# A decoder layer with 160 experts: a first page per expert with units of two pages behind it, in place of one list of pages

## The chip, the cores and the metric

The kernel runs on one core of a Trainium2 chip. The metric is device time in microseconds (us) from the start of the program to its end. The kernel before took 1077.58 us, the median of three runs (1075.34 to 1080.33).

The engines are named as in the profile: PE is TensorE, PEld its weight loads, DVE is VectorE, ACT is ScalarE, POOL is GpSimd and SP is SyncE, which issues most of the DMAs. Every engine works through its own list of instructions, and semaphores set the order between them.

## The reference

One decoder layer in float32, for 4 sequences of 512 tokens with 256 numbers each, and a context of the same shape:

```python
x = layernorm(x + self_attention(x))        # 16 heads of 16
x = layernorm(x + cross_attention(x, ctx))  # softmax over Sim = x.w1 + ctx.w2 + (x*w3).ctx + b,
                                            # then [x, h, x*h, x*hc] @ W_qv + b_qv
x = layernorm(experts(x))                   # no residual: routed + shared expert

probs = sigmoid(x @ router_w.T + expert_bias)            # 2048 tokens x 160 experts
top_w, top_idx = top_k(probs, 8)
top_w = 2.5 * top_w / (sum(top_w) + 1e-9)
routed[t] = sum over the 8: top_w * (silu(x[t] @ w_gate[e].T) @ w_down[e].T)
shared[t] = silu(x[t] @ w_gate_shared.T) @ w_down_shared.T
```

An expert has 128 inner units, so the weights of one are 256 KB. The 2048 tokens make 16,384 routed rows. Which experts they go to follows from the inputs: for these inputs 131 of the 160 experts have at least one row, the rows fill 220 pages of 128 when each expert has its own pages, and the rows beyond each expert's first 128 fill 52 units of 256.

## The kernel before

The kernel runs five stages one after the other.

`project` (L64) makes queries, keys and values for all heads and stores them to memory. POOL sets constant tiles meanwhile, among them `fill`, a row of 258 zeros with a far destination.

`attend` (L232) takes four heads of one batch per step, 16 steps. A step scores (L321), takes row maxima on DVE (L436), scores again with the maxima subtracted (L343), exponentiates on ACT (L413) and weighs the values (L357). In each step SP issues seven loads for the next step, a store, the transfer of the row of maxima into the queries (L297), and then three DMAs that write `fill` over six pages each into the row pool in memory (L303), 48 in all. The pool has to be full of empty rows before a routed row is written to it. `prefetch` then loads the constants of the next stage.

`mix` (L546) does the rest up to the routing, one batch per step, with the steps 1 and 2 in a loop of the engines. A step joins three parts: cross attention of batch n (the row maxima are L1121, the attended sums L790, the products L1183), the routing of batch n-1, and the start of batch n+1 (`measure_heads`, `use_x1`). DVE's order is written out by hand. For the routing it chooses the top eight (`choose`, L993), TensorE counts by matmuls with a matrix of ones how many rows of each expert lie before each token (`rank`), and DVE turns these counts into pages: `count_rows` (L1024), `need_pages`, `new_pages`, `current_pages`, `choose_pages`, `page_experts` (L1039 to L1077). Every expert takes a new page from one common list whenever its last is full, and `page_experts` notes the owner of each page in a table. Per tile of 128 tokens, `weights` (L1104) picks the eight probabilities in the order of the places, by eight comparisons over 160 experts, and `tails` (L1108) writes weight, destination and place. ACT copies each token eight times into `rows` (`copy_rows`, L908). POOL then dispatches a tile: eight indirect DMAs (L1510), each writing 128 rows of 258 numbers to their places in the pool. Of the last batch, one tile is dispatched in this stage and three in the next.

`experts` (L1218) works through the pages in rounds of 16. The table of owners goes through memory (L1257), because SP reads it into its registers.

```python
            for k in range(RING):
                step(At(0, k, RING))
            with eng.Fori(0, POOL_PAGES // ROUND - 1) as i:
                with eng.If(i < more):
                    for k in range(RING, 2 * RING):
                        step(At(i, k, RING))
```

SP loads 256 KB of weights per page (L1285) and the rows of four pages at a time (L1263). PE turns the page (L1305), multiplies by the gate (L1315) and by the down weights (L1323); DVE copies the turned page (L1342) and, per four pages, the weights and destinations (`e_tail`, L1337); ACT applies silu (L1354) and the weight (L1362). POOL sends each page's 128 rows by one indirect DMA to `contributions` (L1376), where each row has its own place; rows that are empty carry a destination out of bounds. A slot of 16 is used again a round later, so DVE (L1337) and ACT wait for the send of the same slot one round before. With 220 pages, 14 rounds run, 224 pages.

`combine` (L1404) adds the eight contributions of each token to the shared expert's and normalizes.

Of the kernel before, what the change touches and what calls it, by code (L numbers as in the profile page):

```python
# [29 lines left out]
P = 128  # L30
# [11 lines left out]
PAGES = (TOKENS * TOP_K + EXPERTS * (P - 1)) // P  # L42
ROUND = 16
POOL_PAGES = -(-PAGES // ROUND) * ROUND
MORE_AT = 3 * P
W_COL, DST_COL = D, D + 1
ROW = D + 2
FILL_PAGES = 6
FILLS = POOL_PAGES // FILL_PAGES
NOWHERE = 1 << 20  # L50
FAR = float(1 << 17)
LN_EPS = 1e-5
# [11 lines left out]
def project(nc, xt, wq, wk, wv, kaux, Q, K, zero, fill, qd, kd, vd):  # L64


    with ExitStack() as ctx:
# [43 lines left out]
        @block.gpsimd  # L111
        def _(pool_eng):

            nc.gpsimd.memset(V[:], 1.0).then_inc(v_ones, 1)
            nc.gpsimd.memset(fill[:], 0.0).then_inc(fill_zero, 1)
            pool_eng.wait_ge(fill_zero, 1)
            nc.gpsimd.memset(fill[:, DST_COL:DST_COL + 1].bitcast(I32), NOWHERE).then_inc(fill_zero, 1)
            pool_eng.wait_ge(fill_zero, 2)
            nc.gpsimd.memset(Q[KP:KR].bitcast(F32), 0.0).then_inc(fill_zero, 1)
            pool_eng.wait_ge(fill_zero, 3)  # L120
            nc.gpsimd.memset(zero[:], 0.0).then_inc(fill_zero, 1)
            pool_eng.wait_ge(fill_zero, 4)
# [109 lines left out]
def attend(nc, ident_d, Q, K, zero, qd, kd, vd, od, fill, pool, pool_filled, prefetch):  # L232
# [7 lines left out]
    with ExitStack() as ctx:  # L240
# [23 lines left out]
        def _(sp):  # L264
# [18 lines left out]
            def step(at):  # L283
# [159 lines left out]
class Order:  # L443
# [3 lines left out]
    def __init__(self, eng, sem, base, per):  # L447
        self.eng, self.sem, self.base, self.per, self.n = eng, sem, base, per, 0
# [5 lines left out]
    def sync(self, but=0):  # L454
        self.eng.wait_ge(self.sem, self.base + (self.n - but))
# [8 lines left out]
    def close(self):  # L464
        assert self.n == self.per, f"{self.n} instructions in order, not {self.per}"

START_ORDERED, ONE_ORDERED, TWO_ORDERED = 28, 56, 97
LN_ORDERED = 2 * TT + 1 + 4 + 3 * 3 + 1  # L470
# [41 lines left out]
CONSTS = {"ident": P, "below": P, "expert": EXPERTS, "page": 3, "slot": TOP_K * TT}  # L512
# [33 lines left out]
def mix(nc, inputs, x, ctx_t, ctx_r, od, rows, place, dispatch, last_sent, pool_filled, x2d, pages_d, spent):  # L546
# [8 lines left out]
    with ExitStack() as ctx:  # L555
# [8 lines left out]
        ones32, ones_row = sb("m_ones32", [P, P]), sb("m_ones640", [P, TT * EXPERTS])  # L564
        O = sb("m_o", [P, TT, D])
        OT = sb("m_ot", [P, DC, S])
        X1, X1b, X2 = (sb(f"m_{n}", [P, TT, D]) for n in ("x1", "x1b", "x2"))
# [9 lines left out]
        junk1, junk = sb("m_junk1", [P, D]), sb("m_junk", [P, TT, EXPERTS])  # L577
        rt = lambda n, d=F32: sb(f"m_{n}", [P, TT, EXPERTS], d)
        lg, pr, rep, need, q, keep, nq, late, key = (rt(n) for n in ("lg", "prob", "rep", "need", "q", "keep", "nq", "late", "key"))
        prw = rt("prob_weights")  # L580
        mask, ri, ni = rt("mask", BF16), rt("ri", I32), rt("ni", I32)
        top, k8, w8 = (sb(f"m_{n}", [P, TT, TOP_K]) for n in ("top", "k8", "w8"))
        tsum = sb("m_tsum", [P, TT])
        count, total = sb("m_count", [P, EXPERTS]), sb("m_total", [P, 1])
        npages, cur = sb("m_npages", [P, TT + 1, EXPERTS], I32), sb("m_cur", [P, TT + 1, EXPERTS])
        slots = sb("m_slots", [P, TT, TOP_K])
        et, ptab, ptab_i = sb("m_page_expert", [P, 3]), sb("m_ptab", [P, 3]), sb("m_ptab_i", [P, 4], I32)
        last_page = sb("m_last_page", [P, 1], I32)
# [10 lines left out]
        routed, lg_done, pr_made, pr_copied, mask_done, ranked, ranks_read = (sem(f"m_{n}") for n in ("routed", "lg_done", "pr_made", "pr_copied", "mask_done", "ranked", "ranks_read"))  # L599
        rows_copied, rows_done, sent, x2_stored, table_done = (sem(f"m_{n}") for n in ("rows_copied", "rows_done", "sent", "x2_stored", "table_done"))  # L600
# [3 lines left out]
        all_sent, all_stored, table_out = sem("m_all_sent"), sem("m_all_stored"), sem("m_table_out")  # L604
# [4 lines left out]
        def run(eng, start, step):  # L609
            start(0)  # L610
            step(0, True, False, True)
            with eng.Fori(1, B - 1) as n:
                step(n, True, True, True)
            step(B - 1, True, True, False)
            step(B, False, True, False)

        @block.sync
        def _(sp):
            def load_o(b):
                sp.dma_start(O[:], od[bass.ds(b, 1)].rearrange("a p t d -> (a p) t d")).then_inc(o_in, 16)  # L620
# [3 lines left out]
            def load_a(b):  # L624

                sp.wait_ge(o_turned, b)
                load_o(b)
                sp.wait_ge(projected, TT * b)
                sp.dma_start(X[:], x[bass.ds(b, 1)].rearrange("a p t d -> (a p) t d")).then_inc(x_in, 16)

            def load_b(b):

                sp.wait_ge(similar, TT * b)
                sp.dma_start(CT[:], ctx_t[bass.ds(b, 1)].rearrange("a p c q -> (a p) c q")).then_inc(ct_in, 16)
                sp.wait_ge(hq_made, DC * b)
                sp.dma_start(CR[:], ctx_r[bass.ds(b, 1)].rearrange("a p t d -> (a p) t d")).then_inc(cr_in, 16)

            def store(b):

                sp.wait_ge(shared_added, b + 1)  # L640
                sp.dma_start(x2d[bass.ds(b, 1)].rearrange("a p t d -> (a p) t d"), XS[:]).then_inc(x2_stored, 16)
                sp.wait_ge(x2_stored, b * 16 + 16)
                sp.sem_inc(all_stored, 1)

            sp.sem_inc(all_stored, 1)
            load_a(1)
            with sp.Fori(0, B - 2) as n:
# [6 lines left out]
            sp.wait_ge(table_done, 3)  # L654
            sp.dma_start(pages_d.rearrange("c p -> p c"), ptab_i[:], allow_slow_non_contiguous=True).then_inc(table_out, 16)
            sp.wait_ge(table_out, 16)

        @block.gpsimd
        def _(pool_eng):
# [3 lines left out]
            pool_eng.sem_inc(all_sent, 1)  # L663
            pool_eng.wait_ge(pool_filled, FILLS * 16)
            with pool_eng.Fori(0, B - 1) as b:
                for t in range(TT):
                    pool_eng.wait_ge(rows_done, b * TT + (t + 1))

                    pool_eng.sem_inc(dispatching, 1)
                    dispatch(t, sent)  # L670
                pool_eng.wait_ge(sent, (b + 1) * (16 * TT * TOP_K))
                pool_eng.sem_inc(all_sent, 1)

            pool_eng.wait_ge(rows_done, (B - 1) * TT + 1)
            pool_eng.sem_inc(dispatching, 1)
            dispatch(0, last_sent)

        @block.tensor
        def _(pe):
# [34 lines left out]
            def rank(m_done):  # L714
# [4 lines left out]
                before, upto = two(0), two(2)  # L719
                for t in range(TT):  # L720
                    for s in range(t):
                        nc.tensor.matmul(before[:, t, 0:EXPERTS], ones[:], mask[:, s], start=s == 0, stop=False)
                        nc.tensor.matmul(upto[:, t, 0:EXPERTS], ones[:], mask[:, s], start=s == 0, stop=False)
                    nc.tensor.matmul(before[:, t, 0:EXPERTS], below[:], mask[:, t], start=t == 0, stop=True)
                    last = nc.tensor.matmul(upto[:, t, 0:EXPERTS], ones[:], mask[:, t], start=t == 0, stop=True)
# [15 lines left out]
            def step(n, part_b, part_c, part_a):  # L741
                tile = lambda t: n * TT + (t + 1)
                if not part_b:
                    share(n)
                    rank(n)
                    return
# [826 lines left out]
```

## Time and profile before

| what | value |
| --- | --- |
| median of three runs | 1077.58 us (1075.34 to 1080.33) |
| the profiled execution's own time | 1076.51 us |
| its span | 1074.6 us |
| PE busy | 804.2 us (75%), 4116 instructions |
| PEld busy | 546.3 us (51%) |
| DVE busy | 549.1 us (51%), 1437 instructions |
| ACT busy | 463.4 us (43%) |
| POOL busy | 360.3 us (34%), 364 instructions |
| moved by DMA | 234.40 MB, 218 GB/s over the span |

The span runs from the first to the last instruction that the profile shows; the program's own time is a little longer. By time the stages are roughly: project to 78 us, attend to 345, mix to 674, the last dispatches and the start of the experts to 715, experts to 1001, combine to the end. The shares of busy time are means over these stages, so the stages are to be read one by one. In the rows below, a row of windows begins with the stretch and its length in us, then the busy time of each engine with its count of instructions in brackets, the clock that TensorE was granted as a share of full speed, the mean busy share of the DMA engines and what they moved; "busy" is the time in which an engine executes, the brackets at the end of a row give its idle time before it and what ended this, and "issue" there means that the engine waited for nothing that the profile shows.

### The profile page before, as it was taken

How to read it: one execution, taken by the hardware profiler on the slowest of the kernel's cores; microseconds unless marked ns; L12 is line 12 of the kernel's file. 1: busy time of each engine (PE TensorE's matmuls, PEld its weight loads, DVE VectorE, ACT ScalarE, POOL GpSimd, SP SyncE). 2: the span in 40 equal slices, each digit the busy share in tenths (PEclk: the TensorE clock that was granted, in tenths of full speed). 3: DMA queues.
4: the chain of work that ended last, by engine and by line, in shares of the span. 5: the costliest groups of instructions: out<-in, count | busy, mean ns of one | idle time of the engine just before them, and what ended most of it. 6: DMA issues, size and time to landing. Idle time of an engine off the chain costs nothing. (4 is left out here: it accounts for less than half of the span.)

```text
span 1074.6 us, 17688 instructions
## 1 busy us (share of the span) xinstructions
PE 804.2 (75%) x4116; PEld 546.3 (51%) x4116; DVE 549.1 (51%) x1437; ACT 463.4 (43%) x966; POOL 360.3 (34%) x364
## 2 busy tenths in 40 slices
PE   8818999999996688877968520059998998998481
PEld 4404444444442456564645410059877777776361
DVE  2116666576660225986979686024333333333397
ACT  3502566556565234524345121036655555555011
POOL 4000000000000000055173663747777777777200
PEclk9955999999999699988989665579999999999696
DMA  6999999999975110133121221769999999999591
GB/s 200 270 209 254 244 235 258 262 229 244 273 214 181 40 54 26 59 114 120 38 99 65 79 98 40 251 204 357 371 369 354 362 353 385 382 388 341 222 420 62
DMA packets 154542, 234.40 MB, mean 218 GB/s; under 512 B 26216, under 2 KB 102546, under 8 KB 150178
## 3 DMA queue, kind: packets, MB, share of 16 engines
q1 hardware_dynamic: 135490, 198.04, 60.4%
q0 software_dynamic: 16896, 33.76, 8.7%
q10 hardware_dynamic: 2112, 2.10, 0.6%
q8 instruction: 17, 0.28, 0.1%
q14 instruction: 27, 0.22, 0.1%
HBM read 142.14 MB, written 103.19 MB: 228 GB/s over the span
## 5 line engine op out<-in xcount | busy, mean ns | idle before, releaser
L1376 POOL DMA_INDIRECT contributions<-e_y,e_tail x224 | 217.9, 973 | 79.3 <-issue 49.7
L436 DVE TENSOR_REDUCE a_mx<-a_psS 128x2 f32<-128x1024 f32 x128 | 152.4, 1220 | 110.5 <-PE a_psS L321 109.3
L1510 POOL DMA_INDIRECT row_pool<-rows,places x128 | 128.7, 1005 | 228.3 <-issue 152.7
L413 ACT ACTIVATE a_e<-a_psT 128x512 f32<-128x512 f32 x256 | 131.8, 604 | 92.7 <-PE a_psT L343 92.6
L1315 PE MATMUL e_psg<-e_xt,e_w 128*128 128x128 f32 x896 | 142.1, 282 | 21.2 <-DVE e_xt L1342 18.6
L1342 DVE COPY e_xt<-e_psx 128x256 f32<-128x256 f32 x224 | 92.5, 424 | 109.8 <-PE e_psx L1305 103.6
L1305 PE MATMUL e_psx<-c_ident,e_x 128*128 128x128 f32 x448 | 86.5, 276 | 82.9 <-DMA e_x<-row_pool 82.8
L1323 PE MATMUL e_psy<-e_w,e_g 128*128 128x256 f32 x448 | 134.7, 382 | 0.0
L1315 PEld LDWEIGHTS e_psg<-e_xt,e_w 128*128 128x128 f32 x896 | 118.4, 193 | 30.8 <-DVE e_xt L1342 26.9
L1362 ACT ACTIVATE e_y<-e_psy,e_tail 128x256 f32<-128x256 f32 x224 | 106.0, 473 | 42.2 <-PE e_psy L1323 40.2
L321 PE MATMUL a_psS<-a_k,a_q 96*128 96x512 f32 x256 | 95.8, 463 | 29.2 <-DMA a_v<-v_heads 27.3
L1305 PEld LDWEIGHTS e_psx<-c_ident,e_x 128*128 128x128 f32 x448 | 62.9, 142 | 107.4 <-DMA e_x<-row_pool 84.3
L343 PE MATMUL a_psT<-a_q,a_k 96*128 96x512 f32 x256 | 102.2, 472 | 15.6 <-DMA a_q<-a_mrow 8.9
L661 POOL MEMSET m_ones<- 128x128 bf16 (+2 forms) x3 | 0.9, 357 | 332.7 <-POOLq L240 332.7
L1354 ACT ACTIVATE e_g<-e_psg 128x128 f32<-128x128 f32 x224 | 62.1, 277 | 106.9 <-PE e_psg L1315 102.0
L343 PEld LDWEIGHTS a_psT<-a_q,a_k 96*128 96x128 f32 x256 | 47.3, 200 | 75.5 <-ACT a_e L413 43.5
L321 PEld LDWEIGHTS a_psS<-a_k,a_q 96*128 96x128 f32 x256 | 49.6, 213 | 70.0 <-issue 52.1
L1337 DVE COPY e_tail<-e_x 128x8 f32<-128x8 f32 x56 | 11.6, 206 | 113.7 <-DMA contributions<-e_y,e_tail 63.9
L1323 PEld LDWEIGHTS e_psy<-e_w,e_g 128*128 128x128 f32 x448 | 68.5, 193 | 0.4 <-ACT e_g L1354 0.4
L357 PE MATMUL a_psO<-a_e,a_v 128*32 128x512 f32 x512 | 68.0, 611 | 0.0
L507 ACT ACTIVATE m_x<-m_ps,m_shift,m_y 128x256 f32<-128x256 f32 x32 | 15.4, 562 | 87.1 <-DVEq L1195 70.9
L1476 DVE TENSOR_REDUCE c_h<-c_c 128x256 f32<-128x1024 f32 x16 | 30.6, 1912 | 21.3 <-DMA c_c<-contributions 20.7
(184 smaller groups left out, 1052.4 us busy)
## 6 DMA issues: line engine op xcount, KB each, us to landing
e_w<-w SPq DMA_DIRECT2D x224, 256.0 KB
row_pool<-fill SPq DMA_DIRECT2D x48, 774.0 KB, 9.3
e_x<-row_pool SPq DMA_DIRECT2D x56, 516.0 KB
c_c<-contributions SPq DMA_DIRECT2D x16, 1024.0 KB, 14.8
a_k<-k_parts SPq DMA_DIRECT2D x32, 256.0 KB
v_heads<-p_v SPq DMA_DIRECT2D x4, 1024.0 KB, 6.8
a_q<-q_parts SPq DMA_DIRECT2D x16, 256.0 KB
a_q<-q_parts SPq DMA_DIRECT2D x32, 128.0 KB
```

The source lines that it names most:

```text
L321: last = nc.tensor.matmul(psS[:, pair, h], Q[0:KR, at.slot, hh, qt * P:(qt + 1) * P], K[0:KR, at.slot, hh], start=True, stop=True)
L343: nc.tensor.matmul(psT[:, i % NT], K[0:KR, at.slot, i % HG, kt * P:(kt + 1) * P], Q[0:KR, at.slot, i % HG], start=True, stop=True).then_in ...
L357: last = nc.tensor.matmul(psO[rows], V[:, at.slot, kt, rows], E[:, kt * HG + hh], start=kt == 0, stop=kt == TT - 1)
L413: nc.scalar.activation(E[:, i], psT[:, i % NT], ACT.Exp, scale=DH ** -0.5).then_inc(expd, 1)
L436: nc.vector.tensor_reduce(mx[:, at.slot, qt, 2 * pair:2 * pair + 2], psS[:, pair], AX, ALU.max).then_inc(maxed, 1)
L1305: last = nc.tensor.transpose(psX[:, at.k % 2, c * P:(c + 1) * P], X[:, at.slot, c * P:(c + 1) * P], ident[:])
L1315: last = nc.tensor.matmul(psG[:, f.k % 2, 0:P], W[:, f.slot, c * INTER:(c + 1) * INTER], XT[:, f.k % 2, c], start=c == 0, stop=c == DC - 1)
L1323: nc.tensor.matmul(psY[:, f.k % 2, 0:D], G[:, f.k % 2], W[:, f.slot, DC * INTER:], start=True, stop=True).then_inc(downed, 1)
L1342: nc.vector.tensor_copy(XT[:, at.k % 2], psX[:, at.k % 2, 0:D].rearrange("p (c q) -> p c q", c=DC)).then_inc(xt_done, 1)
L1362: nc.scalar.activation(Y[:, f.slot], psY[:, f.k % 2, 0:D], ACT.Copy, scale=tail[:, f.slot, 0:1]).then_inc(y_done, 1)
L1376: nc.gpsimd.indirect_dma_start(out=contrib, out_offset=bass.IndirectOffsetOnAxis(ap=tail[:, f.slot, 1:2].bitcast(U32), axis=0), in_=Y[:, f ...
L1510: nc.gpsimd.indirect_dma_start(out=pool, out_offset=bass.IndirectOffsetOnAxis(ap=place[:, t, k:k + 1], axis=0), in_=rows[:, t, k], in_offs ...
```

## The change

The pool has another layout. Each of the 160 experts owns one fixed first page of 128 rows. What an expert has beyond 128 rows goes to units of 256 rows, which lie behind the first pages and are given out batch by batch; an expert's place after its first page is moved by a shift that depends on the units given out before (`grow`). A row now has 280 numbers: the token's 256, its eight weights, its eight destinations and its eight experts' names. One such row serves all eight places, so ACT copies nothing, the normalization writes straight into `rows` (now two buffers of one batch each), and a whole batch is dispatched after `unpack`, with the 32 DMAs of the last batch in the next stage. The weights are found by packing: each probability's bits are split into an upper and a lower half, each put behind a field that orders by expert, and the hardware's top-eight (`max`) sorts them with the places.

The pool is filled by 32 DMAs (two per step) of 13 rows in one run per partition. The loop over the steps of `mix` is unrolled in the program. The lists of first pages and units are made once, after the last batch (`list_entries`, `fill_tables`), and are spread to all partitions by a matmul, so nothing goes through memory.

In `experts` a body has two halves. A half has seven entries: first two units of two pages each (one weight load for both), then five single first pages. So a body has 14 entries and 18 page slots. The number of bodies is the larger of the first pages' count over 10 and the units' count over 4, rounded up. Both lists are padded, and every slot of a body is worked and sent. DVE picks weight and destination of each row by comparing the row's eight names with the expert of the slot (`pick`), in three parts behind the first three entries of a half. A slot's semaphore is now one per half.

```diff
+UNIT = 2 * P
+UNITS = TOKENS * TOP_K // (P + 1) + 1
+LATER = EXPERTS * P
+POOL_ROWS = LATER + UNITS * UNIT
+FILLS = 32
+FILL_ROWS = POOL_ROWS // (FILLS * P)
+CODES = D + TOP_K
+NAMES = CODES + TOP_K
+ROW = NAMES + TOP_K
+FIRST, MORE = 5, 2
+KIND = (None, None, 0, 1, 2, 3, 4)
+PLACE_OF = (FIRST, FIRST + 2, 0, 1, 2, 3, 4)
...
                     for i in range(FILLS // STEPS):
-                        row = (at.n * (FILLS // STEPS) + i) * (FILL_PAGES * P)
-                        sp.dma_start(pool[bass.ds(row, FILL_PAGES * P)].rearrange("(k p) r -> p k r", p=P),
-                                     repeated(fill[:], 1, FILL_PAGES)).then_inc(pool_filled, 16)
+                        row = (at.n * (FILLS // STEPS) + i) * (FILL_ROWS * P)
+                        sp.dma_start(pool[bass.ds(row, FILL_ROWS * P)].rearrange("(p k) r -> p (k r)", p=P),
+                                     fill[:]).then_inc(pool_filled, 16)
...
-                normalize(nc, X2, two(4), y[:, TT:], shift[:, TT:], normed2)
+                if n >= 2:
+                    act.wait_ge(sent[n % 2], n // 2 * (16 * TT * TOP_K))
+                normalize(nc, rows[:, n % 2, :, 0:D], two(4), y[:, TT:], shift[:, TT:], normed2)
...
+                def pack():
+                    dve.wait_ge(mask_done, n)
+                    do(nc.vector.tensor_tensor(chosen[:], pr[:], mask[:], ALU.mult))
+                    do(nc.vector.tensor_tensor(field[:], repeated(C[:, COL["field"]], 1, TT), mask[:], ALU.mult))
+                    do(nc.vector.tensor_scalar(high[:], chosen[:].bitcast(I32), 15, None, ALU.logical_shift_right))
+                    do(nc.vector.tensor_scalar(low[:], chosen[:].bitcast(I32), (1 << 15) - 1, None, ALU.bitwise_and))
+                    do(nc.vector.tensor_tensor(upper[:], high[:], field[:], ALU.add))
+                    do(nc.vector.tensor_tensor(lower[:], low[:], field[:], ALU.add))
...
+                def unpack():
+                    for i, part in enumerate((upper, lower)):
+                        for t in range(TT):
+                            do(nc.vector.max(parts8[:, i, t], part[:, t]))
...
+                    do(nc.vector.scalar_tensor_tensor(step1[:], rank[:], float(P), repeated(shift1[:], 1, TT), ALU.is_ge, ALU.mult))
+                    do(nc.vector.tensor_tensor(step2[:], rank[:], repeated(limit[:], 1, TT), ALU.is_ge))
...
                 if part_c:
+                    pack()
                     add_shared()
                 if part_b:
                     row_max(3)
...
-                if part_c:
-                    need_pages()
-                    new_pages()
-                    current_pages()
...
                 if part_c:
-                    keys()
+                    grow()
                     places()
-                    for t in range(TT - 1):
-                        weights(t)
-                        tails(t)
-                        page_experts(t)
+                    unpack()
+                    dve.sem_inc(rows_done, 1)
...
-                if part_c:
-                    weights(TT - 1)
-                    tails(TT - 1)
...
+                if part_c and not part_b:
+                    list_entries()
+                    fill_tables()
...
+    pages_of = [1 if KIND[j] is not None else 2 for j in range(ENTRIES)]
...
+                sp.wait_ge(turned, at.n - (RING_E - 1))
+                sp.wait_ge(picked, at_half(at) - (HALVES - 1))
+                load_rows(at, v)
+                sp.wait_ge(downed, at.n - (RING_E - 1))
+                load_weights(at, v)
...
+                if part == 0:
+                    dve.wait_ge(x_in[h], 16 * ENTRIES * (at.i + at.k // RING_E + 1))
+                    nc.vector.tensor_tensor(same[:], X[:, slots, NAMES:ROW].bitcast(I32),
+                                            repeated(tables.expert[:, bass.ds(hn, 1)].rearrange("p h s -> p (h s)"), 2, TOP_K),
+                                            ALU.is_equal).then_inc(picking, 1)
...
+                    if not at.first(RING_E):
+                        dve.wait_ge(sent[h], 16 * SLOTS * (at.uses() - 1))
+                    nc.vector.tensor_reduce(weight[:, slots], chosen_w[:], AX, ALU.add).then_inc(picking, 1)
...
-                    nc.gpsimd.indirect_dma_start(
-                        out=contrib, out_offset=bass.IndirectOffsetOnAxis(
-                            ap=tail[:, f.slot, 1:2].bitcast(U32), axis=0),
-                        in_=Y[:, f.slot], in_offset=None, bounds_check=TOKENS * TOP_K - 1,
-                        oob_is_err=False).then_inc(sent[f.slot], 16)
-            for t in range(1, TT):
-                dispatch(t, last_sent)
+                    for k in range(pages(f)):
+                        pool_eng.wait_ge(y_done, pages_done(f) + (k + 1))
+                        nc.gpsimd.indirect_dma_start(
+                            out=contrib, out_offset=bass.IndirectOffsetOnAxis(
+                                ap=dest[:, page(f) + k:page(f) + k + 1], axis=0),
+                            in_=Y[:, page(f) + k], in_offset=None, bounds_check=TOKENS * TOP_K - 1,
+                            oob_is_err=False).then_inc(sent[half(f)], 16)
+            dispatch(B - 1, last_sent)
```

## Rows read from the trace of the kernel before

**Rows 1.** Windows by stage: busy PE, PEld, DVE, ACT, POOL; clock, DMA share, GB/s.

```profile
77.70:345.00 267.30, 246.44 (x1150) 115.73 (x1149) 161.08 (x160) 145.95 (x288) 0.00 (x0) 0.92 0.97 240
345.00:673.70 328.70, 211.41 (x884) 147.29 (x884) 223.20 (x861) 115.27 (x176) 106.26 (x107) 0.82 0.20 70
715.40:1001.30 285.90, 255.22 (x1766) 221.00 (x1764) 99.80 (x274) 166.49 (x444) 217.86 (x224) 0.99 1.01 353
```

**Rows 2.** Groups by line, POOL: busy us, mean ns | idle before.

```profile
L1376 POOL DMA_INDIRECT contributions<-e_y,e_tail x224 | 217.9, 973 | 79.3 <-issue 49.7 <-ACT e_y L1362 17.4 <-DVE e_tail L1337 12.2
```

**Rows 3.** Timeline of POOL, first and last send: start, duration, idle before.

```profile
715.36 0.97 POOL L1376 DMA_INDIRECT contributions<-e_y,e_tail  x1 [11.25 <-DVE e_tail L1337]
...
1000.33 0.97 POOL L1376 DMA_INDIRECT contributions<-e_y,e_tail  x1 [0.30 <-issue]
```

**Rows 4.** Waits of DVE: us in total, times, longest.

```profile
DVE e_tail L1337 <- DMA contributions<-e_y,e_tail: 63.9, 43, 2.5
```

**Rows 5.** Timeline of PE, two pages' turns in a row.

```profile
805.06 0.38 PE L1305 MATMUL e_psx<-c_ident,e_x 128*128 128x128 f32 x2
...
806.15 0.38 PE L1305 MATMUL e_psx<-c_ident,e_x 128*128 128x128 f32 x2
```

**Rows 6.** Windows of two attention steps, columns as in rows 1.

```profile
140.00:156.00 16.00, 13.79 (x64) 6.28 (x63) 8.17 (x8) 7.87 (x17) 0.00 (x0) 0.89 0.99 239
...
296.00:310.50 14.50, 14.21 (x73) 6.63 (x73) 9.98 (x11) 9.04 (x19) 0.00 (x0) 1.00 0.79 217
```

**Rows 7.** Timeline of SP: two of the transfers of maxima, 13 steps apart.

```profile
110.64 0.71 SPq L297 DMA_DIRECT2D a_q<-a_mrow  x1
...
310.53 0.68 SPq L297 DMA_DIRECT2D a_q<-a_mrow  x1
```

**Rows 8.** Timeline of PE in an attention step.

```profile
148.27 0.96 PE L343 MATMUL a_psT<-a_q,a_k 96*128 96x512 f32 x3 [1.77 <-DMA a_q<-a_mrow]
```

**Rows 9.** Timeline of mix: the steps' first row maxima, and marks behind 561.22.

```profile
374.13 0.69 DVE L1121 TENSOR_REDUCE m_nmax<-m_ps 128x1 f32<-128x512 f32 x1 [4.15 <-PE m_ps L757]
...
427.41 0.69 DVE L1121 TENSOR_REDUCE m_nmax<-m_ps 128x1 f32<-128x512 f32 x1 [3.59 <-PE m_ps L757]
...
495.27 0.69 DVE L1121 TENSOR_REDUCE m_nmax<-m_ps 128x1 f32<-128x512 f32 x1 [3.18 <-issue]
...
561.22 0.69 DVE L1121 TENSOR_REDUCE m_nmax<-m_ps 128x1 f32<-128x512 f32 x1 [0.22 <-DVE m_dots L970]
...
573.80 3.67 PE L790 MATMUL m_ps<-m_at,m_cr 128*128 128x512 f32 x8 [1.41 <-DVEq L1036]
...
586.49 1.28 DVE L1183 TENSOR_TENSOR m_pr<-m_hq,m_x1t 128x512 f32<-128x512 f32 x2
...
604.37 1.42 DVE L481 BATCH_NORM_STATS2 m_st<-m_ps 128x6 f32<-128x256 f32 x4
...
621.96 0.69 DVE L1014 TENSOR_TENSOR m_gs<-m_gs,m_ps 128x512 f32<-128x512 f32 x1
```

**Rows 10.** Timeline of POOL, the last dispatch.

```profile
703.14 0.97 POOL L1510 DMA_INDIRECT row_pool<-rows,places  x1 [0.30 <-issue]
```

**Rows 11.** Groups by line, DVE in mix.

```profile
L1104 DVE SCALAR_TENSOR_TENSOR m_junk<-m_key,m_k,m_prob_weights 128x160 f32<-128x160 f32 x128 | 40.5, 382 | 1.0
...
L1052 DVE TENSOR_TENSOR m_q<-m_q,m_need 128x640 f32<-128x640 f32 x4 | 3.3, 826 | 0.1
...
L1042 DVE TENSOR_SCALAR m_ri<-m_ri 128x640 int32<-128x640 int32 x4 | 1.9, 486 | 0.0
...
L1033 DVE TENSOR_TENSOR m_count<-m_ps,m_count 128x160 f32<-128x160 f32 x4 | 1.3, 326 | 0.1
```

**Rows 12.** Windows of 2 us in attention: loads alone, fill alone, constants' loads.

```profile
202.00:204.00 2.00, 1.87 (x6) 0.74 (x5) 1.98 (x2) 2.00 (x6) 0.00 (x0) 1.00 0.97 140
314.00:316.00 2.00, 2.00 (x15) 0.61 (x18) 1.40 (x2) 0.00 (x0) 0.00 (x0) 1.00 1.05 343
334.00:336.00 2.00, 2.00 (x5) 0.79 (x5) 0.36 (x1) 2.00 (x5) 0.00 (x0) 1.00 1.06 434
```

More of the change, by code:

```diff
@@ L508, in normalize @@
                              bias=shift[:, i:i + 1]).then_inc(done, 1)
-CONSTS = {"ident": P, "below": P, "expert": EXPERTS, "page": 3, "slot": TOP_K * TT}
+CONSTS = {"ident": P, "below": P, "far": EXPERTS, "home": EXPERTS, "expert": EXPERTS, "field": EXPERTS, "entry": 3, "slot": TOP_K * TT}
 COL = {}
@@ L543, in load, with mix @@
             sp.dma_start(dst[:], src).then_inc(self.weights_in, 16)
-def mix(nc, inputs, x, ctx_t, ctx_r, od, rows, place, dispatch, last_sent, pool_filled, x2d, pages_d, spent):
+def mix(nc, inputs, x, ctx_t, ctx_r, od, rows, place, dispatch, tables, pool_filled, x2d, spent):
     with ExitStack() as ctx:
@@ L610, in run @@
             start(0)
[L611 to L615, printed above, removed]
+            for n in range(B + 1):
+                step(n, n < B, n > 0, n < B - 1)
         @block.sync
@@ L662, in _ @@
             pool_eng.sem_clear(spent)
-            pool_eng.sem_inc(all_sent, 1)
             pool_eng.wait_ge(pool_filled, FILLS * 16)
[L665 to L676, printed above, removed]
+            for b in range(B - 1):
+                pool_eng.wait_ge(rows_done, b + 1)
+                pool_eng.sem_inc(dispatching, 1)
+                dispatch(b, sent[b % 2])
+            for r in range(2):
+                pool_eng.wait_ge(sent[r], (B - r) // 2 * (16 * TT * TOP_K))
         @block.tensor
@@ L718, in rank @@
                 pe.wait_ge(shared_added, m_done)
-                before, upto = two(0), two(2)
+                before, total = two(0), ps[:, 2, 0:EXPERTS]
                 for t in range(TT):
@@ L745, in step @@
                     rank(n)
+                    pe.wait_ge(spread_done, 1)
+                    for i in range(3):
+                        last = nc.tensor.matmul(ps[:, 4, i * P:(i + 1) * P], ones32[:], spread[:, i], start=True, stop=True)
+                    last.then_inc(tables_spread, 1)
                     return
@@ L1233, in experts @@
[L1233 to L1246 removed]
+        ident, ident_in = tokens.ident, tokens.ident_in
@@ new lines, in experts @@
+        w_in = [sem(f"e_w_in{r}") for r in range(RING_E)]
+        x_in, sent = ([sem(f"e_{n}{h}") for h in range(HALVES)] for n in ("x_in", "sent"))
+        picked, turned, xt_done, gated, silu_done, downed, y_done = (
+            sem(f"e_{n}") for n in ("picked", "turned", "xt_done", "gated", "silu_done", "downed", "y_done"))
+        picking, sending, w_loading, x_loading = (sem(f"e_{n}") for n in ("picking", "sending", "w_loading", "x_loading"))
+        def run(eng, step, drain):
+            more = eng.value_load(tables.more[0:1, 0:1], min_val=0, max_val=BODIES - 1)
+            for k in range(RING_E):
+                step(At(0, k, RING_E))
+            with eng.Fori(0, BODIES - 1) as i:
@@ L1349, in step @@
                 f = at.back(1)
-                if f.within(POOL_PAGES):
+                if f.within(ALL):
                     act.wait_ge(gated, at.n)
```

534 lines of the change are left out of this document (281 added, 253 removed).

## Prediction

> **What bounds the kernel now.** I read the stages first, by windows of the span [rows 1]. Three of them touch the change. The expert stage is read next. GpSimd (POOL) sends one page's output at a time: 224 indirect DMAs of 973 ns, with nothing but issue time between them [rows 2]. From the first to the last there are 223 steps in 284.97 us, 1.278 us each, without a gap [rows 3]. The waits say that nobody is ahead of it: VectorE waits 63.9 us for these sends to land before it may reuse a slot [rows 4]. TensorE is busy 255 of 286 us [rows 1], but when it is not held it starts a page every 1.09 us [rows 5]; 224 pages would need 245. So the expert stage is POOL's queue, not the weights and not the matmuls.
>
> In the attention stage TensorE is busy 246 of 267 us and the DMA engines are at 0.97 [rows 1]. A step in which the DMA engines had room took 14.5 us (DMA share 0.79) [rows 6]; the 13 steps from 110.64 to 310.53 took 15.4 on average [rows 7]. So the two are nearly level: where the row of maxima came late behind other transfers, TensorE stood for 1.77 us [rows 8] and the granted clock of that step fell to 0.89, the step to 16.0 us [rows 6].
>
> The mix stage is a chain through VectorE (223 of 329 us busy), TensorE and ScalarE [rows 1]. The first step, which routes nothing, took 53.3 us from one row maximum to the next; with routing the steps took 67.9 and 65.9, and 60.7 from the last one's to the gate of the last batch (L1014) [rows 9].
>
> **Experts: +35.8 us.** 131 experts have rows and the rest beyond 128 rows per expert makes 52 units. Ten firsts or four units fit in one body, so max(14, 13) = 14 bodies. Each has 18 page slots, and every slot is sent, empty or not: 252 pages for 224. 28 x 1.278 = 35.8 us [rows 3]. The duration does not hang on how many of the 128 rows are real: the 224 sends were all alike. The entries fall to 14 x 14 = 196, so 28 weight loads of 256 KB go; the rows grow from 1,032 to 1,120 B and to 252 pages, 36.1 MB for 29.6. That leaves the bytes where they were, in a longer stage. SyncE issues 28 loads per body of 23.0 us, where it issued 20 per round of 20.4; each entry's rows wait for the picks and its weights for the matmuls of one body earlier, so all of them are due some 20 us after they are asked for. TensorE needs 252 x 1.09 = 275 us of 322. VectorE's picking, some 1.2 us per half by the small operations of mix, hides beside it. A half's picks wait for the sends of that half one body earlier; behind them on VectorE queue the copies of entries 3 to 6, and ScalarE's first output. POOL has the other half, 9 x 1.278 = 11.5 us, to do meanwhile, so this wait is covered with some 8 us to spare. Without that cover it would cost about 3 us per half, 28 times. From below: 0, if sends could overlap (no row shows a step under 1.278).
>
> The Trainium skill (DMA: Bandwidth & Descriptors, Anatomy of one DMA) calls descriptor generation on this path small: many can be emitted before their cost shows. By that rule the 28 pages cost nothing here and the loads decide; that is the third rival. The trace is against it, with 1.278 us for each 128 rows.
>
> **Start of experts: +5.6 us.** Before, 12.2 us lie between the start of the last dispatch and the first send (703.14, 715.36) [rows 3, 10]. Now TensorE waits for seven loads, nine pages (1.29 MB for 0.53): +1.9 at 400 GB/s. The first entries are units, so each of the three steps until the first send has two pages: +3.7. Bounds 2 and 9.
>
> **Mix: -16 us.** VectorE's work per batch, priced by four durations [rows 11]: 0.382 for a weight pick (0.465 with the read behind it), 0.826 for a 640-wide step with two operands, 0.486 with one, 0.326 for a 160-wide step. Removed: 32 picks, 14.9; nine 640-wide with two operands, 7.4; three page lists at 0.9 and a scan at twice a step, 4.3; four with one operand, 1.9; eight 160-wide, 2.6; two counts of half the 640 columns, 0.9; some 20 small ones at half of 0.326 or a little over, by estimate, 3.5: 35.5. Added: ten 640-wide with two operands, 8.2; two with one, 1.0; eight 160-wide, 2.6; seven more of 160 columns at up to 0.326, taken as 1.9; eight maxima under 0.326, 2.5; nine small, 1.7: 17.9. But the 17.6 us saved are not all on the path. In the step at 561.22 [rows 9] the chain after would run so: pack stands before the last row maximum and delays it by 4.3, so the attended sums start 16.7 after 561.22 instead of 12.6. The 8.8 us of page arithmetic that stood before L1166 is gone, but now VectorE waits there for TensorE: L1166 comes at +22.3 and the products are ready at +27.8 (before +26.5). Then grow, places and unpack, 15.0 for the 17 of before; the statistics start at +42.8, before at +43.1. A step gains 0.4. More comes at the step's end: the last tile's picks stood between the logits and the next step, so 2.4 us in one step, 5.4 in the step ending at 495.27 (which also shows 3.18 of issue time, the loop's return, gone when unrolled) and 1.6 ahead of 621.96. Sum 1.2 + 2.4 + 5.4 + 1.6 = 10.6. ScalarE's row copies (four of 1.9 us per batch) were beside VectorE's chain: nothing.
>
> Last batch: before, 82.1 us from 621.96 to the end of the last dispatch at 704.1 [rows 9, 10]. After: choose and pack 8.8, shared sum 1.3, ranks 2.3, counts 1.2, grow without its carried state 8.7, places and unpack 4.9, lists, spreading and tables 7.5, barrier 1.2: 35.9. All 32 dispatches now follow that, where 8 went ahead before: 32 x 1.278 = 40.9. Together 76.8, a gain of 5.4. The table's way through memory is gone in this. The normalization now waits for the dispatch of two batches earlier; that takes 41 us and starts some 60 us ahead, so it is free. POOL's dispatches of the batch before end some 7 us ahead of that start; without that cover they would be late next. Bounds for mix: -38 (all steps at the pace of 53.3, plus 10 at the end) and -5.
>
> **Attention: +25 us.** The fill is 32 DMAs of 1.86 MB for 48 of 0.79 MB: 3.73 MB per step for 2.38. Before, the fill alone moved 343 GB/s [rows 12], 6.9 us a step; with DMA work of about 14.5 us the loads, which reach few partitions (140 GB/s [rows 12]), have 7.6. The rate of 14,560 B runs is not shown. At 343 GB/s the fill takes 10.9 us and the step's transfers 18.5; at the 434 GB/s that the constants' long runs reached [rows 12], 8.6 and 16.2. I take 420, nearer to the row with long runs: 8.9, so 16.5, over the 14.5 that TensorE needs. TensorE then stands in most steps and I add 0.5 for its clock: 17.0 for 15.4, 13 times, 21 us, and 2 each for the two steps ahead. From below 0, if fill and loads overlap; from above 48, at 343 GB/s and with 4 each in those two.
>
> The Trainium skill (DMA: Bandwidth & Descriptors, Specifications) puts the least transfer for line rate at 512 B. By that rule rows of 1,032 B lose nothing, long runs win nothing and the bytes alone count: 10.9 us, 48 for the stage. The trace is against it so far as 434 GB/s stands beside 343.
>
> Project (a longer memset on POOL, hidden behind 50 us of projection) and combine stay.
>
> **Sum.** 35.8 + 5.6 - 16 + 25 = +50.4 on the profiled 1076.51 us (span 1074.6 and 1.9 around it): 1127. The median of the runs is 1.1 us above that profile, inside their spread of 5.
>
> **Rivals.** First, the fill is hidden: +25.4, 1102. For it: DMA waits of TensorE in this stage are few. Against: 0.97 share. Second, the fill costs the full bytes: +73, 1150.
>
> Third, on the other side: the expert stage is paced by weight loads. Then 196 entries for 224 take 286 x 196/224 = 250 us, -36, and the total is 1076.5 - 36 + 5.6 - 16 + 25 = 1055. For it: DMA share 1.01 and 353 GB/s in the stage [rows 1]. Against: POOL's even 1.278 and rows 4. It decides if POOL can send a page in 250/252 = 0.99 us.
>
> Fourth, not what it says: the lists hold a body more or fewer, 18 x 1.278 = 23 us either way: 1104 or 1150. The counts have 131 firsts, one over 13 bodies; a single expert less would do it, but the nearest has margin.
>
> **Chances.** Forecast (1108 to 1142) 0.50, first rival 0.22, second 0.15, third 0.06, fourth 0.07. The range takes in the first two rivals with mix at its bounds: 1088 to 1165. About 0.5% (5.4 us) is what a measurement of this kernel can tell from no change. Faster by that needs the third rival, 0.06; within it, mix at its lower bound and a hidden fill (-38 + 41 = +3), 0.03; slower 0.91.
>
> **What would show it.** POOL's sends: 252 at 1.278 without gaps, 322 us. If TensorE or VectorE's picks lead, gaps above 0.31 stand before sends. Attention: mrow issues 16 to 18 apart, waits of TensorE for a_q on most steps. Mix: row maxima about 60 apart, POOL's 32 last dispatches in one run. Wrong if sends come faster than 1.2 us, if attention stays within 3 us, or if the steps of mix fall under 56.

## The result and the profile after

The changed kernel took 1172.15 us, the median of nine runs (1162.61 to 1173.86), for 1076.79 of the kernel before on the same chip (ten runs): 1.0867 times as long, with a 95% interval of 1.0836 to 1.0898. The forecast was 1127 with a range to 1165, so the direction was right and the size was not. The profiled execution took 1166.91 us (span 1165.1), 90.4 more than that of before. By stages:

| stage, from and to | before | after | difference | forecast |
| --- | --- | --- | --- | --- |
| attention and what is ahead of it, to the first row maximum of mix | 374.13 | 388.00 | +13.9 | +25 |
| mix, from there to the start of the last dispatch | 329.01 | 315.28 | -13.7 | -16 |
| start of the experts, to the first send | 12.22 | 16.07 | +3.9 | +5.6 |
| experts, first send to last | 284.97 | 370.95 | +86.0 | +35.8 |

Combine is within 0.6 us of before. Mix and the start of the experts came out near their forecast. The experts took 50 us more than theirs; attention took 11 us less, which hides a part of that in the total.

Windows of the changed kernel, by the same stages as [rows 1], and 2 us of attention in which the fill runs alone (columns as there):

```profile
77.70:360.00 282.30, 251.31 (x1152) 116.74 (x1150) 160.84 (x160) 146.06 (x288) 0.00 (x0) 0.91 0.96 305
360.00:703.00 343.00, 213.98 (x866) 150.34 (x866) 178.54 (x611) 85.39 (x157) 127.62 (x130) 0.79 0.26 90
719.30:1091.30 372.00, 298.05 (x1761) 258.31 (x1759) 120.17 (x354) 165.87 (x443) 245.38 (x252) 0.91 0.81 269
330.00:332.00 2.00, 2.00 (x15) 0.73 (x12) 1.57 (x2) 0.00 (x0) 0.00 (x0) 1.00 1.00 422
```

In the expert stage (third row) no engine is full any more: POOL 245 of 372, PE 298, and the DMA engines fell to 0.81 from 1.01. So the bound is something that none of these columns shows. POOL's sends, which answer to [rows 2, 3], as a group and then the first and the last in time:

```profile
L1438 POOL DMA_INDIRECT contributions<-e_y,e_dest x252 | 245.4, 974 | 141.6 <-ACT e_y L1425 86.8 <-issue 54.9
```

```profile
719.35 0.97 POOL L1438 DMA_INDIRECT contributions<-e_y,e_dest  x1 [15.09 <-ACT e_y L1425]
...
1090.30 0.97 POOL L1438 DMA_INDIRECT contributions<-e_y,e_dest  x1 [0.30 <-issue]
```

There are 252 sends of 974 ns, as forecast, but now POOL waits 86.8 us for pages, 15.1 of it ahead of the first. The waits of PE say what is late, and where [rows 4] had VectorE waiting for sends there is no such row left:

```profile
PE e_psx L1348 <- DMA e_x<-row_pool: 111.0, 25, 52.6
```

(Columns: us in total, times, longest.) 52.6 of it is the wait for the stage's first rows; the other 24 are one at nearly every half, 2.4 us on average. The rows come late. That could be the transfers themselves or the engine that asks for them. The queue's own view of SP settles it. Its instructions over one half, with start and duration (the eight lines left out ahead of 912.92 are four pairs like the two before them; the last line is the start of the eleventh half after 904.79):

```profile
904.79 0.34 SPq L1303 DMA_DIRECT2D e_x<-row_pool  x1
905.39 0.33 SPq L1298 DMA_DIRECT2D e_w<-w  x1
906.15 0.33 SPq L1303 DMA_DIRECT2D e_x<-row_pool  x1
906.74 0.33 SPq L1298 DMA_DIRECT2D e_w<-w  x1
...
912.92 0.33 SPq L1303 DMA_DIRECT2D e_x<-row_pool  x1
913.51 0.33 SPq L1298 DMA_DIRECT2D e_w<-w  x1
917.68 0.34 SPq L1303 DMA_DIRECT2D e_x<-row_pool  x1
...
1051.15 0.34 SPq L1303 DMA_DIRECT2D e_x<-row_pool  x1
```

An entry takes SP 1.3 us, rows and weights together, and behind the seventh the next DMA starts only 4.2 us after the last (913.51, 917.68). What stands in that hole are the register instructions that read the half's seven entries (line L1309, durations as min/median/max in ns):

```profile
L1309 SPq FUSED_REGOPS  x222: 66/147/159, 665.1 to 1050.5; - x111
L1309 SPq SEQ_ASSERT  x196: 18/18/24, 665.3 to 1050.7; - x196
L1309 SPq TENSOR_LOAD <-t_entry x28: 958/1696/2977, 664.1 to 1047.2; - x28
```

And SP waits for nobody once the stage runs; these are its only waits there (us in total, times, longest):

```profile
SPq L1326 <- DVE e_dest L1396: 0.4, 1, 0.4
SPq L1330 <- PE e_psy L1368: 0.4, 2, 0.2
```

From 904.79 to 917.68 are 12.9 us for one half; the eleven halves from 904.79 to 1051.15 take 13.3 each, so a body takes SP 26.6 us, more than POOL's 18 sends (23.0). The same view of the kernel before, over eight pages, with its table read between 908.00 and 911.69:

```profile
904.52 0.39 SPq L1263 DMA_DIRECT2D e_x<-row_pool  x1
905.25 2.26 SPq L1285 DMA_DIRECT2D e_w<-w  x4
908.00 0.38 SPq L1263 DMA_DIRECT2D e_x<-row_pool  x1
911.69 2.25 SPq L1285 DMA_DIRECT2D e_w<-w  x4
914.35 0.38 SPq L1263 DMA_DIRECT2D e_x<-row_pool  x1
...
924.62 0.39 SPq L1263 DMA_DIRECT2D e_x<-row_pool  x1
```

904.52 to 924.62 are 20.1 us for 16 pages, beside POOL's 16 by 1.278, 20.45. SP was level with POOL before the change already, and [rows 1 to 5] don't show it: issuing instructions are not counted as busy.

SP does not explain the whole stage. Near its end POOL stands still for 10 us, long after SP's last load was issued (1059.71). The two sends at this gap; then TensorE's wait ahead of the gate of the last entry, for nothing that the profile shows; and what TensorE's own queue did in it:

```profile
1077.60 0.97 POOL L1438 DMA_INDIRECT contributions<-e_y,e_dest  x1 [0.30 <-issue]
1089.02 0.97 POOL L1438 DMA_INDIRECT contributions<-e_y,e_dest  x1 [10.45 <-ACT e_y L1425]
```

```profile
PE e_psg L1359 <- issue: 12.8, 1, 12.8
L1284 PEldq COMPARE_BRANCH  x18: 214/214/216, 1072.2 to 1084.8; - x18
```

L1284 is the test whether a body is left. The loop over bodies has 31 turns (`BODIES` is 32, the first body stands ahead of it), and 13 find a body. Each engine goes through the other 18, and the rest of the last two entries stands behind the loop: 12.6 us from the first empty test to the last. Before, 4 of 17 turns were empty, TensorE waited 2.3 us for them, and no step from send to send was longer than 1.29 us. So of the 86.0 us, 10.1 (11.42 less 1.28) belong to empty turns of the loop and not to SP. This is read from the trace and the program; no run changed the number of turns.

### The profile page after: what moved, and what is told of

It reads as the page before. It is cut to its first block and busy times, and to the rows that moved or that the text cites. A ratio compares the mean times of both kernels' runs of the same rounds, so it can differ in the third digit from the quotient of the medians.

```text
span 1165.1 us, 17430 instructions
## 1 busy us (share of the span) xinstructions
PE 855.6 (73%) x4098; PEld 587.7 (50%) x4098; DVE 525.5 (45%) x1271; ACT 431.8 (37%) x946; POOL 389.5 (33%) x391
## 5 line engine op out<-in xcount | busy, mean ns | idle before, releaser
L1438 POOL DMA_INDIRECT contributions<-e_y,e_dest x252 | 245.4, 974 | 141.6 <-ACT e_y L1425 86.8
L1404 DVE COPY e_xt<-e_psx 128x256 f32<-128x256 f32 (+1 forms) x196 | 98.2, 501 | 287.1 <-PE e_psx L1348 278.3
L1348 PE MATMUL e_psx<-c_ident,e_x 128*128 128x128 f32 x504 | 97.2, 298 | 111.0 <-DMA e_x<-row_pool 111.0
L1359 PE MATMUL e_psg<-e_xt,e_w 128*128 128x128 f32 (+1 forms) x784 | 153.4, 321 | 12.8 <-issue 12.8
L1368 PE MATMUL e_psy<-e_w,e_g 128*128 128x256 f32 x504 | 147.6, 394 | 0.0
L1418 ACT ACTIVATE e_g<-e_psg 128x128 f32<-128x128 f32 (+1 forms) x196 | 60.4, 308 | 206.3 <-PE e_psg L1359 205.7
L1425 ACT ACTIVATE e_y<-e_psy,e_weight 128x256 f32<-128x256 f32 x252 | 113.4, 473 | 50.1 <-PE e_psy L1368 43.3
L354 PEld LDWEIGHTS a_psT<-a_q,a_k 96*128 96x128 f32 x256 | 48.0, 203 | 88.5 <-ACT a_e L424 42.5
L1368 PEld LDWEIGHTS e_psy<-e_w,e_g 128*128 128x128 f32 x504 | 88.8, 200 | 6.5 <-issue 0.4
L1511 PE MATMUL c_ps<-c_c,c_ident 128*128 128x256 f32 x128 | 33.5, 407 | 6.1 <-DMA c_c<-contributions 5.8
L762 PE MATMUL m_ps<-m_ct,m_et 128*128 128x512 f32 x64 | 31.7, 633 | 6.5 <-ACT m_x1t L870 6.5
```

Of the source, the lines that this page charges most:

```text
L354: nc.tensor.matmul(psT[:, i % NT], K[0:KR, at.slot, i % HG, kt * P:(kt + 1) * P], Q[0:KR, at.slot, i % HG], start=True, stop=True).then_in ...
L1348: last = nc.tensor.transpose(psX[:, at.k % 2, (c * n + k) * P:(c * n + k + 1) * P], X[:, page(at) + k, c * P:(c + 1) * P], ident[:])
L1359: last = nc.tensor.matmul(psG[:, f.k % 2, 0:n], W[:, f.slot, c * INTER:(c + 1) * INTER], XT[:, f.k % 2, c * n:(c + 1) * n], start=c == 0, ...
L1368: last = nc.tensor.matmul(psY[:, f.k % 2, k * D:(k + 1) * D], G[:, f.k % 2, k * P:(k + 1) * P], W[:, f.slot, DC * INTER:], start=True, sto ...
L1404: nc.vector.tensor_copy(XT[:, at.k % 2, 0:n], psX[:, at.k % 2, 0:n]).then_inc(xt_done, 1)
L1425: nc.scalar.activation(Y[:, page(f) + k], psY[:, f.k % 2, k * D:(k + 1) * D], ACT.Copy, scale=weight[:, page(f) + k:page(f) + k + 1]).then ...
```

## The experiments

The theory to test is that SP's own instructions pace the experts (theory SP). Rival L: the small row loads are late by themselves. Rival P: POOL's sends pace the stage. Each experiment was timed with the kernel before on the same chip, whose medians there were 1081.0 to 1082.2 us.

**Two reads.** SP reads each half's list twice.

```diff
                 if j == 0:
                     _, listed[h] = nc.values_load_multi_w_load_instructions(...)
+                    _, listed[h] = nc.values_load_multi_w_load_instructions(...)
```

> The changed kernel with each half's list of seven entries read into SyncE's registers twice. Theory SP (SyncE's own instructions pace the experts: 13.2 us per half, no gaps): the second read costs a load of 1.6 us and seven range checks of 0.26, 3.4 us in each of the 26 halves that are listed inside the stage, +90, about 1262 us. Rival L (SyncE has room; a half's seven small row loads land late by themselves): within 5 us of 1172. Rival P (GpSimd's sends pace it): the same 1172.

Measured: 1253.97 us, 1.1579 times the kernel before (1.1502 to 1.1656). First send to last took 458.1 us for 371.0: 87.1 more, 3.35 for each of 26 halves. POOL's row shows the time as waiting for pages:

```profile
L1441 POOL DMA_INDIRECT contributions<-e_y,e_dest x252 | 245.8, 975 | 228.3 <-ACT e_y L1428 183.8 <-issue 44.5
```

No transfer and no send was added, only register instructions of SP, and the stage became longer by their time.

**No range checks.** The read of a list checks that each entry lies between 0 and 160. Without these checks:

```diff
-                        engines=[mybir.EngineType.SP], min_val=0, max_val=EXPERTS)
+                        engines=[mybir.EngineType.SP], min_val=0, max_val=EXPERTS,
+                        skip_runtime_bounds_check_because="the lists hold 0 to EXPERTS alone")
```

> The changed kernel with the range checks of the listed entries left out, nothing else. Theory SP: 26 halves by 7 checks of 0.255 us are 46 us off SyncE's queue; a body falls from 26.5 to 22.8 us of SyncE, and GpSimd's 18 sends, 23.0 us, take over: stage 322 to 328 us for 371, total about 1125. Rival L: no transfer changes, so 1172. Rival P: 1172.

Measured: 1121.97 us, 1.0348 (1.0289 to 1.0407); first send to last 325.1 us. POOL's group, and SP's row loads at the start of two halves that follow each other:

```profile
L1439 POOL DMA_INDIRECT contributions<-e_y,e_dest x252 | 246.0, 976 | 97.0 <-issue 53.9 <-ACT e_y L1426 43.1
```

```profile
903.76 0.33 SPq L1303 DMA_DIRECT2D e_x<-row_pool  x1
...
915.15 0.33 SPq L1303 DMA_DIRECT2D e_x<-row_pool  x1
```

A half takes SP 11.4 us here and 11.5 on average over the stage, for 13.3; a body takes it 23.0, level with POOL's 23.0: over the whole stage only one step from send to send is longer than 1.35 us. It is the one at the loop's end, 4.9 us for 11.4, because POOL now still has pages to send while TensorE goes through the empty turns. So of the 45.8 us that the stage fell, 6.5 come from there and 39 from SP's pace. With nothing changed but register instructions, the experts took 40.1 us more than before, where 35.8 were forecast. Rivals L and P, which asked for 1172, fall.

**More sends.** The last page of each half goes out twice, the second time to a place of its own in memory.

```diff
+                        if at_entry(f) == ENTRIES - 1:
+                            nc.gpsimd.indirect_dma_start(out=spare, ...).then_inc(sent[half(f)], 16)
                         nc.gpsimd.indirect_dma_start(
                             out=contrib, ...
```

> The changed kernel with the last page of each half sent a second time, to an own place in memory: 280 sends for 252. Theory SP: 20 sends of 1.278 us are 25.6 us per body, still under SyncE's 26.5, so 0 to +5. Rival P: 28 sends by 1.278 are +36, about 1208. Rival L: +4 from 3.7 MB more.

Measured: 1174.41 us, 1.0817 (1.0765 to 1.087); the stage took 373.8 us, 2.9 more. POOL had room for 28 more sends, and rival P falls a second time.

**The kernel before with two reads.**

```diff
                     _, page_experts[:] = nc.values_load_multi_w_load_instructions(...)
+                    _, page_experts[:] = nc.values_load_multi_w_load_instructions(...)
```

> The kernel before with each eight entries of its table read twice. Theory SP: before, too, SyncE never waits (20.3 us per round beside GpSimd's 20.45), so a second read of 0.6 us and eight checks of 0.26, 2.7 us, 26 times, shows almost in full: +65 to +70, about 1145. Rival P, as the prediction had it (only GpSimd paces the kernel before, SyncE has room): within 5 us of 1077.

Measured: 1143.96 us, 1.0538 (1.0481 to 1.0594); first send to last 350.7 us for 285.0, +65.8. SP had no room in the kernel before either.

**The kernel before without range checks.** The same edit as above on its table's read.

> The kernel before with the range checks of its table left out. Theory two bounds (before, SyncE and GpSimd are level): SyncE falls from 20.3 to 16.2 us a round, GpSimd's 16 sends stay at 20.45, so 0 to -3, about 1076. Rival Q (only SyncE paced the kernel before, and GpSimd's even 1.278 us was its echo): 26 by 8 by 0.255 are -53, about 1024.

Measured: 1085.24 us, 1.0039 (1.0011 to 1.0068); the stage took 285.8 us. The experts did not gain, so POOL's 1.278 us are a bound of their own and rival Q falls. SP now has room, which its waits show (it waits for turned pages 15 times; in the profile of before this row had one wait, of 5.8 us):

```profile
SPq L1272 <- PE e_psx L1306: 13.9, 15, 6.3
```

The 0.4% more is not explained by the experts. In this profile attention's 13 steps took 205.0 us for 199.9; in that of the run with two reads, whose attention is the same code, they took 203.7. So profiles of one code differ by that much, and the cause stays open. Together with the run before it: the kernel before had two bounds at one level, and the change moved SP's further than POOL's.

**Fill in mix.** Half of the changed kernel's fill is issued in the first two batches of mix, whose DMA share is 0.26. (`fill` is kept allocated for it.)

```diff
-                    for i in range(FILLS // STEPS):
+                    for i in range(1):
...
             load_a(1)
+            fill_more(16, 24)
             for n in range(B - 2):
                 load_b(n + 1)
+                if n == 0:
+                    fill_more(24, 32)
```

> The changed kernel with one fill per step of attention and the other 16 in the first two batches of mix. Theory F (the fill's bytes set the attention step): 1.86 MB a step for 3.73 brings the step from 16.55 back to between 14.5 and 15.4 us, -15 to -27 over 13 steps, and mix, whose DMA share is 0.26, hides the rest: 1145 to 1157. Rival H (the steps are longer for another reason than the fill): 1172. Rival M (mix's own loads queue behind the fills): -15 in attention, +5 to +15 in mix.

Measured: 1141.76 us, 1.0565 (1.051 to 1.0621). The transfer of maxima of the 2nd step and of the 15th, 13 steps apart as in [rows 7]; of the changed kernel, then of this run:

```profile
110.36 0.70 SPq L308 DMA_DIRECT2D a_q<-a_mrow  x1
...
325.54 0.68 SPq L308 DMA_DIRECT2D a_q<-a_mrow  x1
```

```profile
106.64 0.70 SPq L308 DMA_DIRECT2D a_q<-a_mrow  x1
...
296.39 0.67 SPq L308 DMA_DIRECT2D a_q<-a_mrow  x1
```

16.55 us a step became 14.60, and the first row maximum of mix came at 359.0 for 388.0. That is 29 us: 25.4 over the 13 steps, as expected, and 3.7 ahead of them, so the time fell below the expected 1145. The difference is clear of what profiles of one code differ by: in five profiles with the attention of the changed kernel the 13 steps took between 211.2 and 221.0 us. Mix took as long as without the fills (315.9 us to the start of the last dispatch). The fill did set the attention step; rivals H and M fall.

**Fill by rows.** The same bytes, page by page, in rows of 1,120 B.

```diff
-                        ....rearrange("(p k) r -> p (k r)", p=P), fill[:])
+                        ....rearrange("(k p) r -> p k r", p=P), repeated(fill[:, 0:ROW], 1, FILL_ROWS))
```

> The changed kernel with the same 3.73 MB of fill per step written as rows of 1,120 B, page by page, in place of one run of 14,560 B per partition. Theory R (the length of the runs sets the rate, as the prediction priced it): 343 GB/s for 420, 2.0 us more a step, +26 to +30, about 1200. Rival B (bytes alone count from 512 B on): 1172.

Measured: 1198.81 us, 1.1093 (1.1024 to 1.1162); the 13 steps took 242.4 us, 18.65 each. Two microseconds in which this fill runs alone:

```profile
358.00:360.00 2.00, 2.00 (x15) 0.61 (x18) 1.34 (x2) 0.00 (x0) 0.00 (x0) 1.00 1.02 316
```

316 GB/s stand beside the 422 of the long runs. Rival B, bytes alone, falls.

**The kernel before with its fill moved.** The same edit: one fill per step, 32 in mix.

> The kernel before with one fill per step of attention and the other 32 in the first two batches of mix. Theory F: the 13 steps fall from 15.4 to about 14.5 us, -12, mix as it was: about 1065. Rival M: the loads of mix come late, 0 to +5.

Measured: 1065.01 us beside 1082.19, 0.985 (0.9798 to 0.9903). The 13 steps took 189.65 us for 199.89, and the first row maximum came 12.4 us sooner; the medians, both of one chip, differ by 17. This version beats both kernels.

**An aligned list.** The list is padded from seven numbers per half to eight.

```diff
-        self.entry = sb("t_entry", [P, BODIES * HALVES, ENTRIES], I32)
+        self.entry = sb("t_entry", [P, BODIES * HALVES, ENTRIES + 1], I32)
```

> The changed kernel with the list of entries padded from seven to eight numbers per half, so that each half's list starts at a multiple of 32 B; seven are read as before. Theory A (the read takes 1.70 us, where the kernel before read eight numbers in 0.57, because it starts at an odd place): 1.1 us less for each of 26 halves, -29, about 1143. Rival N (the read is slower for another reason): 1172.

Measured: 1161.14 us, 1.0712 (1.0631 to 1.0793); the stage fell by 12.4 us to 358.5, less than half of what was expected:

```profile
L1309 SPq TENSOR_LOAD <-t_entry x28: 922/1132/1608, 675.1 to 1045.8; - x28
```

A read takes 1.13 us for 1.70. So where the list starts explains a part; why it still takes twice the 0.57 of the kernel before stays open. That SP's reads go over into the stage's time nearly whole is shown once more: 26 by 0.57 are 14.7.

**Both.** No range checks, and the fill in mix.

> The changed kernel without range checks and with half of the fill moved to mix. Theories SP and F together: -45 (as without the checks) and -30 (as with the fill moved) from 1172, about 1095; GpSimd's 252 sends in 322 to 326 us. If the two stood in each other's way, less: up to 1120.

Measured: 1095.49 us, 1.0129 (1.0091 to 1.0167); the experts took 325.5 us, the 13 attention steps 189.8. The two gains add up. What is left against the kernel before is above all POOL's 28 pages more: 35.8 of the experts' 40.5 us, and 4.1 are the step at the loop's end (5.4 us).

## Why the prediction was wrong, by its own steps

**The experts.** +86.0 for +35.8. The step that failed is "SyncE issues 28 loads per body of 23.0 us, where it issued 20 per round of 20.4; each entry's rows wait for the picks and its weights for the matmuls of one body earlier, so all of them are due some 20 us after they are asked for." It counted SP's loads and asked what they wait for, but gave SP's own time no price. Priced from rows of before it would have been: a load of weights 0.58 us of the queue (2.26 for four), a load of rows 0.74 (904.52 to 905.25), and the read of eight entries some 3 us of the hole from 908.00 to 911.69. A half is then 7 by 1.32 and about 3, some 12.2, a body 24.5, above POOL's 23.0: some 20 us over 13 bodies could have been seen. The runs showed 26.6 a body. Most of the further 2.1 us is the read, twice a body, which took 1.70 us where the kernel before shows 0.57; that could not be seen before. In all SP's pace cost 40 of the 50.2 us over the forecast. The other 10.1 are a term that the prediction put at nothing without asking: it counted 14 bodies, and not the 18 turns of the loop that find none, where before had 4. With SP out of the way the term was right: 325.1 less 285.0 are +40.1 for the +35.8 of the forecast, 3.6 of it at the loop's end, and the sends came at 1.278 us. "So the expert stage is POOL's queue" was half of the truth: removing work from SP alone gained nothing there, adding work to it cost 66 us.

The signs that were said to show it did: "if TensorE or VectorE's picks lead, gaps above 0.31 stand before sends". The gaps came; the engine behind them was not in the list of rivals. The third rival looked at weight loads as bytes; what paced was the issue of the loads and the reads of the lists. The ends of the range do not follow from its own sentence either: the first two rivals with mix at its bounds give 1080 and 1161, for the stated 1088 and 1165. The measured time lies above both.

**Attention.** +13.9 for +25. The step of 16.5 us by DMA work was right: 16.55 measured, and the fill alone moved 422 GB/s where 420 was taken. That it agrees to 0.1 us is luck: in the five profiles with this attention a step took 16.2 to 17.0 us. Too much in this profile were the 0.5 us per step for TensorE's clock (the granted clock of the stage is 0.91, for 0.92 in [rows 1]), which lie within that spread, and the 4 us for the two steps ahead (the second step's transfer came at 110.36 for 110.64). The Trainium skill (DMA: Bandwidth & Descriptors, Specifications), by which rows above 512 B reach line rate, would leave the fill by rows where the changed kernel was; its 13 steps took 27 us more, and 316 GB/s stand beside 422.

**Mix.** -13.7 for -16. First row maxima, the last gate and the last dispatch, as in [rows 9, 10]:

```profile
388.00 0.69 DVE L1155 TENSOR_REDUCE m_nmax<-m_ps 128x1 f32<-128x512 f32 x1 [4.14 <-PE m_ps L762]
...
441.73 0.69 DVE L1155 TENSOR_REDUCE m_nmax<-m_ps 128x1 f32<-128x512 f32 x1 [3.51 <-PE m_ps L762]
...
505.64 0.69 DVE L1155 TENSOR_REDUCE m_nmax<-m_ps 128x1 f32<-128x512 f32 x1 [2.36 <-PE m_ps L762]
...
567.20 0.69 DVE L1155 TENSOR_REDUCE m_nmax<-m_ps 128x1 f32<-128x512 f32 x1 [2.36 <-PE m_ps L762]
...
594.01 0.69 DVE L1212 TENSOR_TENSOR m_pr<-m_hq,m_x1t 128x512 f32<-128x512 f32 x1 [2.04 <-ACT m_hq L912]
...
609.65 1.43 DVE L486 BATCH_NORM_STATS2 m_st<-m_ps 128x6 f32<-128x256 f32 x4
...
625.59 0.69 DVE L1005 TENSOR_TENSOR m_gs<-m_gs,m_ps 128x512 f32<-128x512 f32 x1 [1.84 <-ACT m_gs L933]
```

```profile
703.28 0.97 POOL L1571 DMA_INDIRECT row_pool<-rows,places  x1 [0.30 <-issue]
```

The steps are 53.7, 63.9, 61.6 and 58.4 us long, for 53.3, 67.9, 65.9 and 60.7: 10.2 less, 10.6 forecast. The sum agrees better than its parts: the second step gained 4.0 (5.8 forecast) and the third 4.4 (2.8). In the step at 567.20 the products are ready at +27.5 (+27.8 forecast) and the statistics start at +42.5 (+42.8), although 17.6 us of VectorE's work were counted off each batch: the chain, not the sum, was the thing to price. That sum was too large as well: from the first row maximum to the last dispatch VectorE was busy 169.6 us for 215.5, 11.5 less per batch. The last batch gave 3.5 us of 5.4: the 32 dispatches end at 704.25 and began 38.1 us behind the gate, for 35.9.

**Start of the experts.** +3.9 for +5.6, inside the bounds of 2 and 9; how it splits between loads and steps was not looked into.

## What to carry to other kernels

An engine that issues DMAs has a rate like any other, though a profile's busy columns leave it out: add up its issues, register reads and checks for one round, and set the sum beside the pace of the stage before moving loads from few large ones to many small ones. An issuing engine that waits for nothing can be the bound, and two engines can be level without the second one showing in any wait; here a run that gave it more work and one that gave it less told. Count the turns of a loop, too, and not only the work in them: the empty ones stand ahead of whatever follows the loop. A stage with idle transfer engines ahead or behind (here mix) is the place for bulk writes that another stage (here attention) cannot hide.

## What the runs showed of the hardware that was not expected

Reading seven numbers from a tile into SP's registers took 1.70 us at the median (958 to 2977 ns), 1.13 when each list began at a multiple of 32 B, and eight numbers of the kernel before's table 0.57. The range checks of these seven numbers cost some 1.8 us of SP per half (13.3 less 11.5, on average). An empty turn of a loop took TensorE's queue 0.74 us (17 turns from 1072.2 to 1084.8). Stores of 1,120 B rows in bulk ran at 316 GB/s, stores of 14,560 B runs at 422.
